# First degrees between the second direction's products, and three other moves of VectorE and ScalarE work in a graph network kernel

**Profile.** The page is one execution under the profiler, slowest core; times in us unless marked ns, Lnnn a source line. Parts: engine busy times, 40 slices in busy tenths (PEclk is TensorE's granted clock), DMA queues, the critical chain, the costliest instruction groups (busy, mean ns, idle before and its releaser), DMA issues.

```text
span 994.3 us, 11827 instructions
## 1 busy us (share of the span) xinstructions
PE 968.4 (97%) x4480; PEld 442.0 (44%) x4480; DVE 738.5 (74%) x1156; ACT 454.3 (46%) x638; POOL 36.8 (4%) x43
## 2 busy tenths in 40 slices
PE   6999999999999999999999999999999999999995
PEld 3444444444444444444444444444444444445443
DVE  4999979888886587766758776776686687645756
ACT  3756656554345345523534553463345335412443
POOL 0310100000000000000000000000000010001100
PEclk9999999999999999999999999999999999999997
DMA  9998993234720454184025608601570681042101
GB/s 334 397 414 340 409 323 100 58 87 106 194 82 1 116 158 97 30 214 127 1 84 150 138 12 188 165 8 43 149 175 5 148 227 44 1 127 64 44 1 43
DMA packets 199112, 134.34 MB, mean 135 GB/s; under 512 B 61712, under 2 KB 191376, under 8 KB 194960
## 3 DMA queue, kind: packets, MB, share of 16 engines
q1 hardware_dynamic: 196752, 125.20, 43.3%
q0 software_dynamic: 2304, 8.39, 2.2%
HBM read 102.11 MB, written 16.78 MB: 120 GB/s over the span
## 4 chain that ended last, share of the span: by engine, by line
PE 90%; DVE 4%; ACT 2%; issue 2%; DMA 1%; SPq 1%; ACTq 0%; DVEq 0%
PE bank L1695 36%; PE bank L1824 19%; PE bank L1803 12%; PE bank L1637 11%; PE bank L1816 6%; PE bank L1835 4%; PE bank L1914 1%; DMA tmp<-in_adj 1%; PE bank L1895 1%; ACT areg L705 1%; SPq L375 0%; DVE pq_words L1058 0%; DVE tmp L953 0%; DVE areg L1216 0%; ACT sop_words L568 0%
## 5 line engine op out<-in xcount | busy, mean ns | idle before, releaser
L1695 PE MATMUL bank<-areg,xop_words 128*128 128x512 fp8e4 x1792 | 389.4, 379 | 2.9 <-DVE pq_words L1289 1.7
L1695 PEld LDWEIGHTS bank<-areg,xop_words 128*128 128x128 f16 x1792 | 174.8, 98 | 215.1 <-issue 2.6
L705 ACT ACTIVATE areg<-pq_words 128x512 f16<-128x512 f32 x90 | 56.3, 629 | 176.8 <-DVE pq_words L1289 73.6
L1824 PE MATMUL bank<-areg,pq_words 128*128 128x512 f16 x504 | 119.2, 379 | 0.7 <-DVE areg L1325 0.7
L1637 PE MATMUL bank<-areg,xop_words 128*128 128x512 fp8e4 x512 | 112.9, 383 | 4.2 <-ACT areg L539 4.2
L1824 PE MATMUL bank<-areg,w 128*128 128x512 f16 x378 | 90.9, 379 | 0.5 <-DVE areg L1325 0.5
L1325 DVE SCALAR_TENSOR_TENSOR areg<-pq_words,areg 128x512 f16<-128x512 f32 x90 | 63.1, 702 | 32.3 <-ACT areg L705 30.6
L1637 PEld LDWEIGHTS bank<-areg,xop_words 128*128 128x128 f16 x512 | 50.3, 99 | 66.2 <-issue 7.7
L539 ACT ACTIVATE areg<-tmp 128x2048 fp8e4<-128x2048 int32 x32 | 61.1, 1910 | 36.4 <-DMA tmp<-in_adj 18.7
L1824 PEld LDWEIGHTS bank<-areg,pq_words 128*128 128x128 f16 x504 | 49.2, 98 | 60.4 <-DVE areg L1325 1.2
L1803 PE MATMUL bank<-pq_words,w 128*128 128x512 f16 x288 | 65.4, 379 | 0.0
(11 more groups left out here) (207 smaller groups left out, 1206.7 us busy)
## 6 DMA issues: line engine op xcount, KB each, us to landing
areg<-kept_operands SPq DMA_DIRECT2D x112, 512.0 KB, 4.3
tmp<-in_adj SPq DMA_DIRECT2D x16, 1024.0 KB, 7.1
tmp<-in_adj_t SPq DMA_DIRECT2D x16, 1024.0 KB, 7.8
kept_operands<-xop_words POOLq DMA_DIRECT2D x11, 512.0 KB, 7.9
areg<-in_x SPq DMA_DIRECT2D x8, 512.0 KB, 6.8
kept_operands<-areg SPq DMA_DIRECT2D x4, 1024.0 KB, 10.3
kept_operands<-tmp POOLq DMA_DIRECT2D x5, 512.0 KB, 3.3
pq_words<-in_gate_w SPq DMA_DIRECT2D x6, 384.0 KB, 6.0
```

What stands on the lines that cost most here:

```text
L705: nc.scalar.activation(y_dst(t, g, name)[:, 0, :], src, ACT.Copy, scale=PSC).then_inc(s_yh, 1)
L1695: last = nc.tensor.matmul(dst[:, :], xop[:, m // 2, operand_block(xo, part, m % 2), :], place8[:, mo, m, :], start=first and m == pairs[0] ...
L1824: last = nc.tensor.matmul(dst[:, :], weights(d, wp), yop[:, d, Y_PLACE[name], xp, :], start=False, stop=final and d == 1 and (wp, xp) == P ...
```

**Starting point.**

| what | value |
|---|---|
| time, median of 3 runs | 996.21 us (995.06 to 997.0) |
| the profiled execution's own time | 996.05 us |
| its span in the trace | 994.3 us |
| TensorE busy | 968.4 us (97%) |
| VectorE busy | 738.5 us (74%) |
| ScalarE busy | 454.3 us (46%) |
| mean granted clock of TensorE | 0.993 |
| chain that ended last | PE 90%, DVE 4%, ACT 2%, issue 2% |

**Task.**

```
# x: (2048, 256) float32; adj: (2048, 2048) int32 of 0 and 1
state = x
for _ in range(5):
    s_in  = state @ in_W.T + in_b
    s_out = state @ out_W.T + out_b
    a = concat([A @ s_in, A.T @ s_out, state])
    r = sigmoid(a @ r_W.T + r_b)
    z = sigmoid(a @ z_W.T + z_b)
    h = tanh(concat([A @ s_in, A.T @ s_out, r * state]) @ h_W.T + h_b)
    state = (1 - z) * state + z * h
out = layernorm(x + tanh(state @ o1_W.T + o1_b) @ o2_W.T + o2_b)
```

**Change tried.** The first direction's degrees (`spread_degrees(0, ...)`) are multiplied after rows 1 to 4 of the second direction's products, one chunk at a time, in the bank of chunk 1, half 1; that bank's own products of rows 0 to 6 are done after row 6. ScalarE copies each of those results after the casts of rows 3 to 6, and VectorE makes the first diagonal earlier. The second direction's degrees are multiplied together, one tile later than before, and their four copies are shared by ScalarE (even chunks) and VectorE (odd chunks). In step 1 the low halves of the first weight sums and the first step of the second ones go ahead of `sums_u`. In the tail, the last chunk's head rows take banks 0, 1, 6 and 7, its products no longer wait for the third chunk's residual, and the residual additions and the norm statistics of both chunks have other places in VectorE's list.

```diff
@@ -61,6 +61,8 @@
 RING_A = 11
 GATE_JOBS = len(TJOBS) - RING_A
 
+DEG_ROWS = 7
+
 
 def gnn_program(nc, x, x_t, adj, adj_t, io_w, gate_w, o_w, bias, o2_b, out):
     ctx = ExitStack()
@@ -194,7 +196,8 @@
         s_wh, s_wl = sem("s_wh"), sem("s_wl")
         s_q0, s_q0h, s_q0l = sem("s_q0"), sem("s_q0h"), sem("s_q0l")
         s_p0, s_p0h, s_p0l = sem("s_p0"), sem("s_p0h"), sem("s_p0l")
-        s_diag, s_dg, s_deg_in, s_deg_out = sem("s_diag"), sem("s_dg"), sem("s_deg_in"), sem("s_deg_out")
+        s_diag, s_dg, s_deg_in = sem("s_diag"), sem("s_dg"), sem("s_deg_in")
+        s_deg_even, s_deg_odd = sem("s_deg_even"), sem("s_deg_odd")
         s_tc, s_t = sem("s_tc"), sem("s_t")
         s_kept_a = [sem(f"s_kept_a{i}") for i in range(3)]
         s_kept_b = [sem(f"s_kept_b{i}") for i in range(2)]
@@ -324,7 +327,7 @@
 
         def head_rows(c, j):
             if c == CH - 1:
-                return bank[j][:, 0:D]
+                return bank[(0, 1, 6, 7)[j]][:, 0:D]
             return bank[2 + j // 2 if c == 2 else 6 - j // 2][:, (j % 2) * D:(j % 2 + 1) * D]
 
 
@@ -816,22 +819,34 @@
 
             for k in range(JT + 1, 2 * JT):
                 cast_rows(k)
+                if JT + 3 <= k < JT + 3 + CH:
+                    c = k - JT - 3
+                    act.wait_ge(s_dg, c + 1)
+                    nc.scalar.copy(deg[:, 0, cols(c)], bank[p0_bank(1, 1)][:, :]).then_inc(s_deg_in, 1)
                 if k == JT + 10:
                     split_hi(0, 0, 0)
             act.wait_ge(s_bias, 16)
             for c in range(CH // 2):
                 for f in range(FT):
                     p0_hi(c, f)
-            for c in range(CH):
-                act.wait_ge(s_dg, c + 1)
-                nc.scalar.copy(deg[:, 0, cols(c)], bank[4 + c][:, :]).then_inc(s_deg_in, 1)
+
+            def degrees_even(c):
+                act.wait_ge(s_dg, CH + c + 1)
+                nc.scalar.copy(deg[:, 1, cols(c)], bank[4 + c][:, :]).then_inc(s_deg_even, 1)
+
             act.wait_ge(s_deg_in, CH)
-            for gi in range(3):
-                act.wait_ge(s_deg_out, gi + 1)
-                seed(0, 0, gi)
-            for c in range(CH // 2, CH):
-                for f in range(FT):
-                    p0_hi(c, f)
+            p0_hi(2, 0)
+            degrees_even(0)
+            act.wait_ge(s_deg_even, 1)
+            seed(0, 0, 0)
+            act.wait_ge(s_deg_odd, 1)
+            seed(0, 0, 1)
+            degrees_even(2)
+            act.wait_ge(s_deg_even, 2)
+            seed(0, 0, 2)
+            p0_hi(2, 1)
+            p0_hi(3, 0)
+            p0_hi(3, 1)
             for c in range(CH):
                 gates(0, c)
             for t in range(1, STEPS):
@@ -998,9 +1013,9 @@
                 for f in range(FT):
                     dve.wait_ge(s_q0h, 2 * c + f + 1)
                     lo_of_psum(c, FT + f, bank[2 * c + f], s_q0l)
+            make_diag(0)
             for i in range(4, PAIRS):
                 matrix_sums(i)
-            make_diag(0)
 
             dve.wait_ge(s_ow, 16)
             nc.vector.tensor_reduce(mx[:, 3:4], ow[:, :, 0:D], mybir.AxisListType.XY, ALU.max,
@@ -1038,10 +1053,10 @@
             for c in range(CH // 2):
                 for f in range(FT):
                     p0_lo(c, f)
-            for c in range(CH):
+            p0_lo(2, 0)
+            for c in (1, 3):
                 dve.wait_ge(s_dg, CH + c + 1)
-                nc.vector.tensor_copy(deg[:, 1, cols(c)], bank[4 + c][:, :]).then_inc(s_deg_out, 1)
-            dve.wait_ge(s_deg_out, CH)
+                nc.vector.tensor_copy(deg[:, 1, cols(c)], bank[4 + c][:, :]).then_inc(s_deg_odd, 1)
 
             def rows_lo(n, f):
                 new = state_t[:, :, cols(turn_chunk(n))]
@@ -1174,7 +1189,9 @@
                     last_split_lo(0)
                 update(n, c, 1)
                 if t == LAST and c == CH - 1:
+                    add_rows(2, range(JC // 2))
                     last_split_lo(1)
+                    add_rows(2, range(JC // 2, JC))
                 if c == CH - 1 and t < LAST:
                     row_sums(n)
                     rows_lo(n, 1)
@@ -1222,6 +1239,14 @@
             def residual(c):
                 residual_rows(c, range(JC))
 
+            def add_rows(c, js):
+                dve.wait_ge(s_xb, c + 1)
+                for j in js:
+                    dve.wait_ge(s_o2, 2 * c + 1 + (j if c == CH - 1 else j // 2))
+                    rows = y[:, c % 2, j, :]
+                    nc.vector.scalar_tensor_tensor(rows, head_rows(c, j), UO2, rows, ALU.mult, ALU.add) \
+                        .then_inc(s_y, 1)
+
             def aggregate(js):
                 for j in js:
                     last = nc.vector.bn_aggr(ln_mv[:, j, :], ln_st[:, j, :])
@@ -1241,10 +1266,13 @@
                     ln_link(nc.vector.scalar_tensor_tensor(r, b, 1.5, r, ALU.add, ALU.mult))
 
 
+            def variance(part):
+                js = slice(part * JC, (part + 1) * JC)
+                nc.vector.tensor_scalar(ln_t[:, 0, js], ln_mv[:, js, 1], LN_EPS, None, ALU.add).then_inc(s_var, 1)
+
             def inverse_root_by_act(part):
                 js = slice(part * JC, (part + 1) * JC)
                 var, a, b, r, mr, root = [ln_t[:, i, js] for i in range(6)]
-                nc.vector.tensor_scalar(var, ln_mv[:, js, 1], LN_EPS, None, ALU.add).then_inc(s_var, 1)
                 dve.wait_ge(s_var, part + 1)
                 dve.wait_ge(s_root, part + 1)
                 ln_link(nc.vector.reciprocal(r, root))
@@ -1411,9 +1439,9 @@
                     .then_inc(s_gdeg, 1)
 
             def group(t, g):
+                if t == 1 and g < 2:
+                    weight_full(1) if g else weight_lo(0)
                 sums_u(t, g)
-                if t == 1 and g == 1:
-                    weight_full(1)
                 if not paired(t, g):
                     head_split(g - 2)
                     if g == 3:
@@ -1426,8 +1454,8 @@
                 if g == 0:
                     y_lo(t, g, "y11")
                 sums_v(t, g)
-                if t == 1 and g < 2:
-                    weight_sums(1) if g else weight_lo(0)
+                if t == 1 and g == 1:
+                    weight_sums(1)
                 if paired(t, g) and g == 3:
                     rows_lo(CH * t + 1, 1)
                 y_sum(t, g, "y22")
@@ -1568,11 +1596,14 @@
                     rows_lo(CH * t + 2, 1)
                     rows_lo(CH * t + 3, 1)
 
+            dve.wait_ge(s_deg_even, 1)
             for gi in range(3):
                 degree_part(0, 0, gi)
-            for c in range(CH // 2, CH):
-                for f in range(FT):
-                    p0_lo(c, f)
+            p0_lo(2, 1)
+            p0_lo(3, 0)
+            p0_lo(3, 1)
+            dve.wait_ge(s_deg_even, 2)
+            dve.wait_ge(s_deg_odd, 2)
             for c in range(CH):
                 gates(0, c)
             for t in range(1, STEPS):
@@ -1608,13 +1639,21 @@
                     layer_norm(1)
                     gates(t, 2)
                     gates(t, 3)
-            residual_rows(2, range(JC // 2))
+            statistics(2, 0)
+            statistics(2, 1)
             head_split(CH - 1)
-            residual_rows(2, range(JC // 2, JC))
+            statistics(2, 2)
+            ln_link(statistics(2, 3))
             aggregate(range(JC))
+            variance(0)
+            add_rows(CH - 1, range(JC // 2))
             inverse_root_by_act(0)
-            residual(CH - 1)
+            add_rows(CH - 1, range(JC // 2, JC))
+            for j in range(JC):
+                last = statistics(CH - 1, j)
+            ln_link(last)
             aggregate(range(JC, 2 * JC))
+            variance(1)
             inverse_root_by_act(1)
             normalize(CH - 1, JC, range(JC // 2))
 
@@ -1655,6 +1694,14 @@
                             last = adj_mm(bank[2 * c + f], a8, j, part, f, c)
                     last.then_inc(s_q0, 1)
 
+            def spread_degrees(d, c, dst):
+                nc.tensor.matmul(dst[:, :], ones[:, :], diag[d][:, c * JC:(c + 1) * JC, :],
+                                 start=True, stop=True).then_inc(s_dg, 1)
+
+
+            late_c, late_f = 1, 1
+            late_bank = bank[p0_bank(late_c, late_f)]
+            pe.wait_ge(s_const, 2)
             for j in range(JQ):
                 pe.wait_ge(s_cast, JT + j + 1)
                 for c in (2, 3, 0, 1):
@@ -1662,30 +1709,34 @@
                         if j == 0:
                             pe.wait_ge(s_q0h, p0_bank(c, f) + 1)
                             pe.wait_ge(s_q0l, p0_bank(c, f) + 1)
+                        if (c, f) == (late_c, late_f) and j < DEG_ROWS:
+                            continue
                         for part in range(2):
                             adj_mm(bank[p0_bank(c, f)], at8, j, part, f, c)
+                if 1 <= j <= CH:
+                    if j == 1:
+                        pe.wait_ge(s_diag, 1)
+                    else:
```

(32 more changed lines are left out.)

**Estimate beforehand.** The prediction took TensorE, busy for 97% of the span, to bound the kernel. Its terms, -1.8 + 0.3 - 1.6 + 0.9 - 1.4 = -3.6 us, gave 992.6 us, with a range of 990.8 to 994.8 us.

**Effect.** The kernel needs nearly the same time, 0.45% less.

The changed kernel takes 991.47 us (median of 8 runs, 990.08 to 993.84) against 996.14 us before (8 runs). The ratio is 0.9955 with a 95% interval of 0.9946 to 0.9964, so it is 4.7 us faster. The profiled executions span 994.3 us before and 989.7 us after.

The account below looks back on a forecast made before the run.

Parts of the forecast that it names:

- TensorE bounds the kernel, and only its idle stretches and the tail can pay.: Whole kernel: TensorE is busy for 97% of the span; only closing its idle stretches or shortening the tail pays.
- The end of step 0: Before the first gate tile: 1.90 us of TensorE idle time nearly closes, about -1.8 us, with 0.3 us possibly lost.
- the new handshakes: Step 0, after rows 2 to 4: product, cast and copy waiting on each other may cost 0.3 us.
- The feared slower kernel: Rows 2 to 5: without slack, four handshakes cost 1.5 us each, giving 998.3 us; chance of slower by over 0.2% 0.05.
- The low halves fit in VectorE's idle time: Step 1, first group: moved into VectorE's 2.55 us of idle time, they spare TensorE's wait, -1.6 us.
- The second weights' conversion, moved ahead of its sum, costs 0.9 us.: Step 1, next group: the sum releasing ScalarE's seed comes after the conversion, so TensorE gets about 0.9 us of delay.
- The tail: Last head products start about 1.9 us earlier; last aggregation 0.8 to 1.9 us earlier, taken as 1.4 us.
- the fast case: Tail: if the 24 products run fast, the last aggregation comes 1.9 us earlier.
- The five terms: Step 0 gain -1.8, handshakes +0.3, step 1 low halves -1.6, conversion +0.9, tail -1.4: -3.6 us.

**Why the prediction came near, and which of its terms were mis-sized.**

The kernel went from 996.14 to 991.47 us; the forecast was 992.6 us with a range of 990.8 to 994.8 us. The main cause is the order of VectorE's list: with only the first weight sums' low halves ahead of the sums that TensorE waits for, and the tail's additions and statistics moved, the kernel before went to 992.61 us, a ratio of 0.9966 (0.9955 to 0.9977), against 0.9955 (0.9946 to 0.9964) for the whole change: 3.4 of about 4.5 us. The degrees at the end of step 0 give 1.9 us more in the trace, and one further move, the second weights' conversion put ahead of a sum, takes 0.93 us back.

- *TensorE bounds the kernel, and only its idle stretches and the tail can pay.* This held. TensorE has 4480 matmul instructions in both profiles; 1.9 us at the end of step 0, 1.47 and -0.93 us in step 1 and 2.48 us in the tail make 4.9 us, and the traced span fell by 4.6 us, from 994.3 to 989.7 us. (0.6 us more of waits in later steps, which the change does not touch, and 0.2 us gained ahead of the degrees make the difference, to within 0.1 us.)
- *The end of step 0: 1.8 us gained, 0.3 us lost to the new handshakes.* The gain was 1.9 us (idle time ahead of the first gate tile 1.90 before, none after); the cost did not appear: no wait of TensorE for the four early copies is in the trace, and in the stretch that holds them, 80 to 100 us, it is busy for 19.99 us. That two engines share the later copies is only part of it: with the first degrees late again (and the second ones a tile later with them) and the copies still shared, the idle time was 1.15 us. The feared slower kernel, with 1.5 us lost at each of four handshakes, did not come about.
- *The low halves fit in VectorE's idle time: 1.6 us.* They did: TensorE's wait for the third sum fell from 1.66 to 0.19 us, a gain of 1.47 us.
- *The second weights' conversion, moved ahead of its sum, costs 0.9 us.* It cost 0.93 us (TensorE's idle time in the first gates 1.16 before, 2.09 after). With that one move undone the idle time was 1.1 us again. The forecast gives no working for its 0.9 us, but its mechanism is the one in the trace, a round trip that lost its cover: VectorE now waits 0.84 us for ScalarE's seed, where the conversion of 1.75 us used to run. From the start of the first of conversion and sum to the row that takes up the seed, VectorE needs 3.20 us (266.58 to 269.78) instead of 2.27 us (270.18 to 272.45), which is the 0.93 us. VectorE does not pass over the wait to later work, so the conversion cost nothing behind the sum that releases ScalarE, and ahead of it delayed both engines. The Trainium skill, on the page "PSUM — Partial Sum Buffer", section "Engine vs sequencer instructions", says that the queues of ScalarE and VectorE are strict first-in first-out; the 0.84 us of idle time with other work further down the list agree.
- *The tail: 0.8 us with slow products to 1.9 us with fast ones, taken as 1.4 us.* This term was mis-sized: it measured 2.48 us (from the last chunk's first tanh to the last aggregation 10.61 before, 8.13 us after). The forecast left open whether the products would be fast, and took a value in between. They were fast: after 1.5 us of idle time the 24 products took 2.78 us at a granted clock of 1.00, while before, after 3.33 us of idle time, they took 5.30 us at 0.50. And even the fast case was short by 0.6 us. VectorE's rows show three gains: it no longer stands idle for the last products (0.98 us before), the last two additions of the third chunk's rows no longer stand behind the split of the last chunk's hidden layer into halves (0.79 us), and the trip to ScalarE for the root, for which VectorE waited 0.34 us, is covered by additions; smaller shifts are the rest of the 2.48 us. The forecast does not show how its 1.9 us were put together, so which of these it left out stays open.
- *The cause in the tail.* The new order of VectorE's list is enough for the whole gain. With the old banks and TensorE's old wait for the residual rows put back, the stretch stayed at 8.12 us, since those rows are added before the first tanh. With the old list and the new banks it was 9.39 us, so an early and fast TensorE alone brings about half (1.22 of 2.48 us), and the order of the additions the other half.

The five terms, as traced, add up to -4.9 us, so the forecast sum of -3.6 us was 1.3 us short, mostly because the tail was under-sized by 1.1 us and the handshakes were put 0.3 us too dear. That the measured -4.7 us lies nearer to the forecast is in part luck: in the trace, 0.6 us of longer waits in steps 2 to 4, which no term of the forecast held, took back some of the gain.

**What to carry to other kernels.**

Where an engine works down a list, look in the timeline for its idle time just ahead of a sum that another engine waits for, and put unrelated work there; but leave long work behind the instruction that releases another engine if its own next step needs the answer, since it then covers the round trip (here 0.9 us were lost when it was put ahead). In a tail, count a matmul burst at the clock that its idle time leaves it: bringing the products 1.8 us nearer to TensorE's earlier work also halved their duration. If a wait is met early by a new order of work, the banks that were to spare the wait are not needed.

**What the runs showed of the hardware.**

The windows view shows the clock of the last head products (stretch, length, then busy time of TensorE, its weight loads, VectorE, ScalarE and GpSimd with instructions, granted clock, DMA share, GB/s). Before:

```profile
981.63:984.30 2.67, 2.67 (x13) 1.92 (x14) 1.97 (x12) 0.32 (x2) 0.00 (x0) 0.50 0.00 0
```

After:

```profile
977.74:979.20 1.46, 1.46 (x14) 1.31 (x15) 1.43 (x4) 0.64 (x1) 0.00 (x0) 1.00 0.04 11
```

The same instructions run at 1.2 GHz (0.50) behind 3.33 us of idle time and at 2.4 GHz (1.00) behind 1.50 us; behind 1.57 us (with the tail's old list and the new banks) they took 2.78 us as well. The Trainium skill, on the page "TensorE: Matmul & The Clock Gate", section "What's actually happening", names these two levels, the lower one for an idle array; the traces agree with 5.30 and 2.78 us for the 24 products.

Neighbouring rows of VectorE overlap a little: additions that start at 981.53 and take 0.88 us end at 982.41, and the statistics behind them start at 982.33. Where VectorE does not wait, the durations of such rows, added up, therefore come out longer than the stretch that they fill.
